# Two per-row coefficients spread to all partitions by DMA through DRAM instead of by fp32 transposes on TensorE

## The diff under test

The coefficients of row i are stored to a small DRAM tensor and read back, broadcast to all partitions, into a `coef_b` that both VectorE and GpSimd read. Both DMAs are issued by SyncE, in its one order of work: row i's pair stands behind the stores of y of row i-1's turn and ahead of row i's DMA transposes; the read waits for the store to land. The transposes, the copy on ScalarE and the PSUM tile go. Three waits are also moved: the output products await V's last low part only before their second group of passes, and the last mirrored half is added after 8 passes of the first V product instead of 4.

```diff
--- before.py
+++ after.py
@@ -59,6 +59,7 @@
     UPPER = NT * (NT - 1) // 2
     DIAG = 2 * UPPER
     columns = nc.dram_tensor("columns", (2, N), F32, kind="Internal").ap()
+    coefs = nc.dram_tensor("coefs", (NT, 2 * P), F32, kind="Internal").ap()
     row_base = [sum(NT - 1 - r for r in range(i)) for i in range(NT)]
 
 
@@ -105,7 +106,6 @@
     GRAM_BANKS = (2, 0)
 
     V_FIRST = 4
-    SPREAD_LATE = 5
     OWN_ROWS = 3
     v_before = [(), (5,)] + [()] * (NT - 2)
     v_around = [(4,), (6,), (7,)] + [()] * (NT - 3)
@@ -137,7 +137,6 @@
         row_ps = [banks[0:NT, 6, n * P:(n + 1) * P] for n in range(2)]
         deg_ps = banks[:, 6, 0:2]
         dinv_ps = banks[:, 6, 2:4]
-        spread_ps = banks[:, 7, 0:2 * P]
 
 
 
@@ -162,7 +161,8 @@
         rmask = sb("rmask", [P, N - P])
         a_row = sb("a_row", [P, 2, N - P])
         e_row = sb("e_row", [P, 2, N - P])
-        coef_b = sb("coef_b", [P, 2, P])
+        coef_b = sb("coef_b", [P, 2 * P])
+        coef_of = coef_b[:].rearrange("p (q k) -> p k q", k=2)
         k_row = sb("k_row", [P, 2, N - P], F16)
 
         wpart = sb("wpart", [P, 3, DC])
@@ -213,6 +213,7 @@
         column_turned = signal("column_turned")
         deg_ready = signal("deg_ready")
         mirror_ready = signal("mirror_ready")
+        coef_stored = signal("coef_stored")
         coef_spread = signal("coef_spread")
         out_ready = signal("out_ready")
 
@@ -229,7 +230,6 @@
         e_scaled = signal("e_scaled")
         mirror_copied = [signal("mirror_l_copied"), signal("mirror_g_copied")]
         low_l_ready = signal("low_l_ready")
-        coef_b_ready = signal("coef_b_ready")
         k_hi_ready = signal("k_hi_ready")
         low_hi = signal("low_hi")
         nmean_ready = signal("nmean_ready")
@@ -411,6 +411,16 @@
             spread(0, nsq_b)
             spread(1, rn_b)
 
+            def spread_coef(i):
+
+                sp.wait_ge(coef_ready, i + 1)
+                sp.dma_start(coefs[i].rearrange("(q k) -> q k", k=2), coef[:, i, :]).then_inc(coef_stored, DMA)
+                sp.wait_ge(coef_stored, DMA * (i + 1))
+                if i > 0:
+                    sp.wait_ge(low_l_scaled, i)
+                    sp.wait_ge(low_g_scaled, i)
+                sp.dma_start(coef_b[:], coefs[i:i + 1].broadcast_to([P, 2 * P])).then_inc(coef_spread, DMA)
+
             def turn(i, part):
 
                 sp.wait_ge((k_hi_ready, k_lo_ready)[part], i + 1)
@@ -432,6 +442,7 @@
                 sp.dma_start(y_rows[i], rows[:, i, :]).then_inc(y_stored, DMA)
 
             for i in range(NT):
+                spread_coef(i)
                 if i < LAST:
                     turn(i, HI)
                     turn(i, LO)
@@ -552,22 +563,14 @@
                     last = nc.tensor.matmul(deg_ps[:, k:k + 1], tile, ones[:], start=True, stop=True)
                 last.then_inc(deg_ready, 1)
 
-            def spread_coef(i):
-
-                pe.wait_ge(coef_ready, i + 1)
-                if i > 0:
-
-                    pe.wait_ge(coef_b_ready, i)
-                    pe.wait_ge(low_l_scaled, i)
-                for k in (L, G):
-                    last = nc.tensor.transpose(spread_ps[:, k * P:(k + 1) * P],
-                                               coef[:, i, k:k + 1].broadcast_to([P, P]), ident[:])
-                last.then_inc(coef_spread, 1)
-
             def out_product(i, out, cols, between=None):
                 left = kt[i % KT_SLOTS]
                 passes = [(j, a, b) for a, b in ((HI, HI), (HI, LO), (LO, HI)) for j in range(NT)]
                 for n, (j, a, b) in enumerate(passes):
+                    if i == 0 and n in (0, NT):
+
+                        pe.wait_ge(proj_hi, SETUP + NT)
+                        pe.wait_ge(proj_drained, ZS + NT - 1 + n // NT)
                     if n == 0:
 
                         if i < LAST:
@@ -586,7 +589,6 @@
 
             def out_row(i, between=None):
 
-                pe.wait_ge(proj_drained, ZS + NT)
                 before = [r for r in range(i) if out_banks[r] == out_banks[i]]
                 if before:
 
@@ -703,7 +705,7 @@
             turn_columns(0, nsq, nsq_ready)
 
             def last_mirrored(n, passes):
-                if n == DC:
+                if n == 2 * DC:
                     add_mirrored(L, 1).then_inc(gram_ready[L], 1)
 
             v_job(0, between=last_mirrored)
@@ -717,11 +719,6 @@
             v_job(3)
             gram_row(0, G)
             for i in range(NT):
-                def spreading(n, passes):
-
-                    if n == (passes // 2 if i < SPREAD_LATE else passes * 3 // 4):
-                        spread_coef(i)
-
                 if i < LAST:
                     gram_row(i, L)
                 degrees(i)
@@ -730,9 +727,9 @@
                 for t in v_before[i]:
                     v_job(t)
                 for t in v_around[i]:
-                    v_job(t, between=spreading)
+                    v_job(t)
                 for r in out_in_row[i]:
-                    out_row(r, between=spreading)
+                    out_row(r)
             for r in rest(out_in_row):
                 out_row(r)
 
@@ -830,14 +827,6 @@
                 part = e_row[:, i % 2, 0:(LAST - i) * P]
                 nc.scalar.activation(part, part, ACT.Identity, scale=coef[:, i, G:G + 1]).then_inc(e_scaled, 1)
 
-            def copy_coef(i):
-
-                act.wait_ge(coef_spread, i + 1)
-                if i >= 2:
-
-                    act.wait_ge(low_added, i - 1)
-                nc.scalar.copy(coef_b[:, i % 2, :], spread_ps[:, G * P:(G + 1) * P]).then_inc(coef_b_ready, 1)
-
             def slot_free(i):
                 if i >= KT_SLOTS:
 
@@ -907,7 +896,6 @@
                     row_hi(i)
                 for t in v_before[i]:
                     v_hi(t)
-                copy_coef(i)
                 for t in v_around[i]:
                     v_hi(t)
                 if i > 0:
@@ -1197,9 +1185,9 @@
                     dve.wait_ge(low_l_diag_ready, 1)
                 else:
                     dve.wait_ge(low_l_ready, i)
-                dve.wait_ge(coef_b_ready, i + 1)
+                dve.wait_ge(coef_spread, DMA * (i + 1))
                 for t, run in low_columns(L, i):
-                    factor = spread_ps[:, L * P:(L + 1) * P].unsqueeze(1).broadcast_to([P, t.stop - t.start, P])
+                    factor = coef_of[:, L].unsqueeze(1).broadcast_to([P, t.stop - t.start, P])
                     last = nc.vector.tensor_tensor(run, run, factor, ALU.mult)
                 last.then_inc(low_l_scaled, 1)
 
@@ -1361,9 +1349,9 @@
 
             def scale_low(i):
 
-                pool.wait_ge(coef_b_ready, i + 1)
+                pool.wait_ge(coef_spread, DMA * (i + 1))
                 for t, run in low_columns(G, i):
-                    factor = coef_b[:, i % 2, :].unsqueeze(1).broadcast_to([P, t.stop - t.start, P])
+                    factor = coef_of[:, G].unsqueeze(1).broadcast_to([P, t.stop - t.start, P])
                     last = nc.gpsimd.tensor_tensor(run, run, factor, ALU.mult)
                 last.then_inc(low_g_scaled, 1)
 
```

## The program it belongs to

```python
z_l = h @ W_lang.T; z_g = h @ W_grav.T; v = h @ W_V.T          # h = x[core], 1024 x 512
zn = z_l / max(norm(z_l), EPS)
A_l = max(zn @ zn.T, 0) * not_eye
A_g = exp(-max(sq + sq.T - 2 * z_g @ z_g.T, 0) / (2 * sigma**2)) * not_eye
K_l = (A_l * adj) / max(rowsum(A_l * adj), EPS)                # K_g likewise
K = w_l * K_l + (1 - w_l) * K_g
y = layernorm(x + (K @ v) @ W_O.T)
```

## Baseline

| what | value |
|---|---|
| time, median of 3 runs | 182.36 us (180.68 to 182.41) |
| profiled execution: its own time, span of its slowest core | 180.44 us, 178.7 us |
| PE busy | 171.1 us (96%), 994 matmuls |
| DVE, ACT, POOL busy | 137.6, 78.7, 93.4 us |
| chain that ended last | PE 73%, POOL 10%, ACT 5%, DMA 3% |
| granted TensorE clock, 8 cores | 0.993 to 1.0 |
| coefficients of rows 0 to 7 written (L1175 ends) | 92.8, 104.7, 115.8, 125.8, 134.1, 141.6, 148.2, 155.2 |
| GpSimd's scaling of rows 0 to 7 begins (L1367) | 100.3, 110.9, 120.8, 129.5, 137.1, 145.2, 151.7, 157.7 |
| broadcasts rn_b<-columns, 512 KB, issue to landing | 4.7 us |
| y<-xs, 128 KB, issue to landing | 1.7 us (SyncE's queue), 1.9 us (ScalarE's) |
| VectorE L1191 (both operands in SBUF) | 0.94 us for 768 columns in row 1; 1.62 us for 640 columns in row 2, beside GpSimd's L1367 and L1374 |

### Its profile

The page is one execution under the profiler, slowest core; times in us unless marked ns, Lnnn a source line. Parts: engine busy times, 40 slices in busy tenths (PEclk is TensorE's granted clock), DMA queues, the critical chain, the costliest instruction groups (busy, mean ns, idle before and its releaser), DMA issues.

```text
span 178.7 us, 2724 instructions; the slowest of 8 cores (177.5 to 178.7 us)
## 1 busy us (share of the span) xinstructions
PE 171.1 (96%) x994; PEld 98.8 (55%) x994; DVE 137.6 (77%) x258; ACT 78.7 (44%) x143; POOL 93.4 (52%) x108
## 2 busy tenths in 40 slices
PE   7699999999999999999999999999999999999990
PEld 3378886444444697445565645545465664544560
DVE  0499799996993389883679999999999975975133
ACT  0565499314921263251245055251525436346381
POOL 2289816600730000524195776565787756997841
PEclk9999999999999999999999999999999999999999
DMA  4996990998000000313000322203422314141043
GB/s 130 250 305 153 268 293 15 352 288 301 0 4 0 0 4 1 117 28 94 0 0 2 63 44 44 44 8 67 121 59 81 73 41 176 37 154 59 4 175 119
DMA packets 13900, 17.74 MB, mean 99 GB/s; under 512 B 8496, under 2 KB 8768, under 8 KB 13760
## 3 DMA queue, kind: packets, MB, share of 16 engines
q1 hardware_dynamic: 12880, 15.35, 30.1%
q10 hardware_dynamic: 1008, 2.23, 3.7%
HBM read 13.63 MB, written 2.11 MB: 88 GB/s over the span
## 4 chain that ended last, share of the span: by engine, by line
PE 73%; POOL 10%; ACT 5%; issue 4%; DMA 3%; DVE 3%; POOLq 0%; DVEq 0%; ACTq 0%
PE banks L471 28%; PE banks L505 18%; PE banks L583 8%; PE banks L636 6%; PE banks L619 5%; PE banks L516 4%; DMA xT<-xT 3%; POOL xT L1367 2%; PE banks L610 2%; ACT xs L877 2%; POOL lnp L1387 2%; POOL low_g_late L1367 2%; ACT squares_of L871 1%; POOL wg L1374 1%; POOL wl L1374 1%
## 5 line engine op out<-in xcount | busy, mean ns | idle before, releaser
L471 PE MATMUL banks<-wvo,xs 128*128 128x512 f16 x96 | 22.1, 379 | 0.0
L583 PE MATMUL banks<-vo,wl 128*128 128x512 f16 x96 | 21.7, 379 | 0.1
L583 PE MATMUL banks<-vo,wg 128*128 128x512 f16 (+2 forms) x120 | 21.6, 336 | 0.0
L471 PE MATMUL banks<-xs,wg 128*128 128x512 f16 x96 | 21.1, 379 | 0.0
L505 PE MATMUL banks<-zl 128*128 128x384 f16 (+3 forms) x120 | 19.4, 315 | 0.0
L505 PE MATMUL banks<-zg 128*128 128x384 f16 (+3 forms) x120 | 19.3, 315 | 0.0
L583 PEld LDWEIGHTS banks<-vo,wg 128*128 128x128 f16 x120 | 10.8, 98 | 9.4
L1342 POOL TENSOR_TENSOR rmask<-mask,rn_b 128x896 f32<-128x896 f32 (+6 forms) x7 | 8.9, 1271 | 13.1 <-DVE low_l L1158 7.5
L471 PEld LDWEIGHTS banks<-xs,wg 128*128 128x128 f16 x96 | 9.3, 98 | 11.1 <-DVE zl L1004 0.3
L505 PEld LDWEIGHTS banks<-zl 128*128 128x128 f16 x120 | 10.9, 98 | 8.3
L583 PEld LDWEIGHTS banks<-vo,wl 128*128 128x128 f16 x96 | 9.3, 99 | 10.4 <-DVE vo L1105 0.5
(11 more groups left out here) (173 smaller groups left out, 363.9 us busy)
## 6 DMA issues: line engine op xcount, KB each, us to landing
mask<-adj SPq DMA_DIRECT2D x1, 4096.0 KB, 16.0
xs<-x SPq DMA_DIRECT2D x8, 256.0 KB, 3.2
y<-xs SPq DMA_DIRECT2D x7, 256.0 KB, 2.0
low_l<-WlT SPq DMA_DIRECT2D x4, 256.0 KB, 7.4
xT<-xT ACTq DMA_DIRECT2D x4, 256.0 KB, 8.1
xT<-xT ACTq DMA_DIRECT2D x2, 512.0 KB, 10.8
low_l<-Wg_blocks SPq DMA_DIRECT2D x2, 512.0 KB, 5.8
low_l<-Wv SPq DMA_DIRECT2D x2, 512.0 KB, 9.1
```

Of the source, the lines that this page charges most:

```text
L471: last = nc.tensor.matmul(out, left(a, c), right(b, c), start=(n == 0), stop=(n == len(passes) - 1))
L583: last = nc.tensor.matmul(out, left[:, a, j, :], vo[:, b, j, cols], start=(n == 0), stop=(n == len(passes) - 1))
```

## Forecast, written ahead of the run

The prediction took TensorE, busy for 96% of the span, to bound the kernel. Its terms summed as 182.4 - 2.0 + 3.2 + 1.0 = 184.6 us, range 180.8 to 188.0.

## Timing with the edit

New time over old: 1.438, so slower.

The kernel became much slower: 260.92 us (median of 7 runs) against 182.41 us, ratio 1.438, 95% interval 1.431 to 1.445. The ratio compares fast runs alone; the quotient of the two medians is 1.430. The forecast was 184.6 us with a range from 180.8 to 188.0.

A forecast was written before the change was run, and what follows sets the result against it.

The forecast's parts named there:

- The gain on TensorE: Sixteen fp32 transposes leave TensorE, 1.8 us, and V's last low part is awaited later, about 0.2: 2.0 us earlier.
- The round trip: Small store of a row's coefficients, then broadcast read: 3.3 to 4 us per row, from a like pattern's 1.32 us between issues.
- Rows 0 to 4 nearly free: In rows 0 to 4 the scaling came 3 to 8 us after the coefficients, so the round trip costs almost nothing.
- Rows 6 and 7 chained: Spreads wait behind output stores: spread 3.5, scaling 2.5, norm 1.2, normalising 0.8 us; row 7's spread at 161.6, not 157.4.
- TensorE would wait for the low part of row 6: TensorE wants it at 164.8 but gets it at about 168: a stall of 3.2 us, ending 1.2 us later than before.
- VectorE's scaling beside GpSimd's: VectorE's scaling reads both operands from SBUF beside GpSimd, which may add another 1 us.

## Review

### Why the prediction was wrong

**The main cause.** The store of a row's coefficients writes 128 packets of 8 bytes into one line of 1 KB of DRAM, and all eight cores do so (each into a tensor of its own). It took 4.7 us (median on the slowest core, up to 8.7) and the read of that line behind it 9.4 us, so on that core a row's coefficients arrived 13 to 15 us after their store was issued. VectorE, which does its work in a fixed order, stood still for 74.6 us in front of them; the kernel lost 78.5 us. With the store as one packet of 1 KB, and nothing else of the two DMAs changed in size or order, the kernel took 201.0 us, 1.08 times the kernel before, instead of 1.44 times. With the packets still 8 bytes but 512 bytes apart, and the read from the input x, the store took 1.4 us and the kernel 198.0 us, against 227.7 us with the same read and the packets together.

The Trainium skill, page "DMA: Bandwidth & Descriptors", section "Specifications", says that below 512 B the DMA engine does a read-modify-write. The traces agree only in part: packets of 8 bytes in lines of their own landed in 1.4 us, so whatever is done for each of them is cheap; what these runs add is that it is dear when many aim at one line. The packets themselves were recorded as moving within 0.3 us in the changed kernel too; the store then took 1.7 to 8.3 us more to land, against 0.4 us (median) with the packets apart. That the writes wait for one another behind that point is the reading that fits; it was not seen. Only one other distance was run, so whether it is the line of 1 KB that counts or a wider stretch of memory is open.

**Why the read was slow too.** The store is the cause: with the store as one packet the same read of the coefficients landed in 3.4 us (median) instead of 9.4. Repetition is not: one line of the input x, read by all partitions, landed in 3.0 us while the stores stayed slow. How the store slows the read is shown in part only. A core waits for its own store to land before it reads, and in the changed kernel the core with the quick store had the slow read (in row 1, 3.1 and 10.3 us against 6.8 and 5.8; so it is in all 64 pairs of store and read). A read of x was slow in the same way: with 128 lines of x read in place of the coefficients, the scaling in rows 0 and 4 began 7.2 to 7.8 us after the read was issued on the four cores whose store had taken 2.7 to 3.3 us, and after 2.8 to 3.6 us on the four whose store had taken 4.1 to 7.5 us. So it is probably the stores of the other cores, not landed yet, that stand in the way of any read. That is not all of it: behind a slow store of the core's own the coefficients still needed 5.1 to 9.4 us (median 6.5) from issue to scaling, and lines of x only 2.5 us (median, in five of 37 cases over 6). A line just written by small packets may be slow to read in itself. No run had the cores apart in time, or read such a line late, so both parts are argued, not shown.

**Step by step.**

1. *The gain on TensorE: eight pairs of transposes at 0.22 us and a later wait, 2.0 us.* The transposes went, as the counts say (994 to 978 matmuls). The gain could not be seen: TensorE no longer set the time and was idle for 70 us of the span. Even with the store as one packet it waited 7.7 us in front of the output products, so its 2 us would hardly have come through.
2. *The round trip at 3.3 to 4 us, by a like pair in the kernel before.* This is the step that failed. The pair looked alike, a small store and a broadcast read, but that store was 8 packets of 512 bytes from 8 partitions, and this one is 128 packets of 8 bytes into a line. Measured: 13.4, 12.6 and 12.5 us in row 1 on three cores, 14.6 in row 7 on the slowest. With the store as one packet it is 5.2 us in row 7, with the packets apart about 4, so the size that was borrowed belongs to those.
3. *Rows 0 to 4 nearly free, as the scaling came 3 to 8 us after the coefficients.* Wrong, because the trip was 13 us and more: VectorE waited 5.9, 5.3, 7.8, 9.4 and 10.6 us there. With the store as one packet, a trip of about 5 us, it was right: VectorE waited nothing in rows 0 to 2 and 0.5 and 0.7 us in rows 3 and 4.
4. *Rows 6 and 7 chained through the stores of y, the layer norms and the scalings.* The mechanism was there; the chain that ended last in the changed kernel runs through it:

```profile
207.45 7.62 DMA coef_b<-coefs
...
215.13 1.28 POOL xT L1355
216.41 1.41 POOL low_g_late L1355
...
219.31 0.82 ACT xs L866
...
220.54 8.69 DMA coefs<-coef
229.25 5.83 DMA coef_b<-coefs
```

   The chain's own work, scaling, norm, normalising, is 5 us from 215.13 to 220.15; store and read together are 14.8 us for row 6 and 14.5 for row 7. At the 3.5 us of the forecast the work would have been the larger part. (Its terms, 3.5 + 2.5 + 1.2 + 0.8 = 8.0 us a row, give 161.3 for the spread of row 7 and not the 161.6 it went on with; 0.3 us change nothing here.)
5. *TensorE would wait for the low part of row 6, 3.2 us.* It waited, but for something else: the output products need a PSUM bank, and the residual that frees it stands behind the scaling in VectorE's order. TensorE's waits for it in the changed kernel, and in the kernel with the store as one packet and VectorE's factor in PSUM (total, times, longest):

```profile
PE banks L586 <- DVE xs L1211: 23.2, 2, 12.7
```
```profile
PE banks L586 <- DVE xs L1211: 8.9, 2, 7.6
```

   The forecast had no term for the clock. After its pauses TensorE ran at a lower granted clock, and the 216 matmuls of the output products took 56.1 us instead of 43.3.

6. *VectorE's scaling beside GpSimd's, 1 us.* Right in kind, too small. Over the eight rows it took 16.3 us instead of 6.2 (0.28, 0.41, 0.54, 0.67, 0.87, 1.02, 1.14 and 1.27 before), 3.48 instead of 1.27 in the last. In the old kernel the two scalings of row 7 started nearly together too (158.03 and 157.66), but VectorE's factor lay in PSUM; the change moved it to SBUF. In the kernel with the store as one packet, the factor back in PSUM gave 1.28 us and took the kernel from 1.079 to 1.054 times the kernel before, about 5 us. The Trainium skill, page "SBUF — State Buffer", section "SBUF: two separate sides", says that a VectorE operation with two inputs in SBUF and a GpSimd operation that reads SBUF take a shared pair of ports by an exclusive lock for a whole instruction; 3.48 us against 1.28 agrees with that. The forecast had its price from another operation of VectorE, 1.62 us for 640 columns against 0.94 for 768; both ran beside GpSimd, but the quick one began 0.06 us before GpSimd's scaling of that row ended and the slow one 0.94 us before.

**What the parts are worth,** in quotients of the medians to the kernel before, taken off in this order: the changed kernel 1.430; with a read from x 1.223 (the slow read is 0.207, 38 us of 182.4); with the packets of the store apart as well 1.065 (the slow store is 0.158, 29 us). What is left, 6.5% to 8%, is a round trip of 4 to 5 us through the chained rows with the collision of the two scalings in it (0.025, 5 us). So a forecast that had known the store would still have been short with 184.6 us, a ratio of 1.012. With the packets apart the trip of rows 4 to 7 was 3.5, 4.4, 4.2 and 4.1 us on the slowest core, close to the forecast's 3.3 to 4, and the kernel was still 6.5% slower: steps 5 and 6 were too small, 3.2 us for TensorE's wait and 1 us for the scaling. With the store as one packet and the factor in PSUM, TensorE waits 8.9 us for the residual, and that kernel is 10 us slower than the one before on its chip. What the moved waits do alone was not run.

### What to carry to other kernels

Before a DMA is costed by another, compare the packets and where they go, not the bytes: a store of a few bytes from each partition into one contiguous line is the worst shape here, 4.7 us for 1 KB, and the reads behind it were slow as well. Gather such values into one partition first, or give each a line of its own. When work moves off the critical engine into a round trip, list what stands behind the wait in the order of every engine that waits (here masks, residuals and the freeing of a PSUM bank on VectorE), for each of them pays the trip in every row. And when an operand of VectorE moves from PSUM to SBUF, look at what GpSimd does at that time: here the same scaling went from 1.27 to 3.48 us.

### What the runs showed of the hardware

- 128 packets of 8 bytes: 1.4 us (median) into lines 512 bytes apart, 2.6 to 8.7 us (median 4.7, slowest core) into one line of 1 KB with eight cores doing the same. The packets were recorded as moving within 0.3 us in both cases but for one row; the landing came a median of 0.4 us after the last of them in the first case and of 5.5 us in the second.
- Reading one 1 KB line 128 times is no slower than reading 128 lines: 3.0 against 2.8 us. Repetition was the first suspect, and it is free.
- The broadcast read of the line that such a store had written took 9.4 us, against 3.4 us when the store was one packet. A read of x behind such a store took 7.2 to 7.8 us where the core's own store was quick, and 2.8 to 3.6 us where it was slow (rows 0 and 4, issue to scaling).
- VectorE's scaling of two times 512 columns took 3.48 us with both operands in SBUF beside GpSimd's, and 1.28 us with one of them in PSUM.
- The granted clock fell with the idle time: a mean of 0.86 instead of 1.0 over the span, 0.67 from 180 to 240 us, where TensorE was busy 24 of 60 us. In that stretch (from 220.15 us on) matmuls of 512 columns stand 0.43 us apart instead of 0.22, which is the lower of the clock's two levels.
